# The add of the rotary embedding on POOL in the second half of an attention and mixture-of-experts kernel

**Trace summary.** How to read it: one execution, slowest core, us unless ns; L and a number is a source line. 1 busy time by engine, 2 the same in 40 slices (tenths; PEclk the granted TensorE clock), 3 DMA queues, 4 the chain that set the end, 5 groups by cost and what they waited for, 6 DMA issues and landing times.

```text
span 2219.4 us, 43557 instructions; the slowest of 8 cores (2196.7 to 2219.4 us)
## 1 busy us (share of the span) xinstructions
PE 1953.6 (88%) x17112; PEld 1400.3 (63%) x17112; DVE 1041.0 (47%) x1972; ACT 736.5 (33%) x1429; POOL 242.0 (11%) x352
## 2 busy tenths in 40 slices
PE   3988979998789988996999999999998999599860
PEld 3954436864357855995999998999997444234320
DVE  4567699648999722221222222222222455355644
ACT  1424227975159955331333333333332000000000
POOL 1052200000010000010010101010100000011105
PEclk9999999999899999997999999999999999899985
DMA  9946694348156487978878786878784578999998
GB/s 247 209 102 134 145 112 78 70 70 104 30 107 106 88 262 224 160 145 202 162 146 162 144 168 138 163 144 167 139 171 172 166 260 268 329 316 324 313 315 272
DMA packets 131016, 390.45 MB, mean 176 GB/s; under 512 B 13812, under 2 KB 48116, under 8 KB 123780
## 3 DMA queue, kind: packets, MB, share of 16 engines
q0 software_dynamic: 38880, 172.09, 44.7%
q1 hardware_dynamic: 67524, 142.69, 20.0%
q10 hardware_dynamic: 24416, 72.88, 9.7%
HBM read 449.63 MB, written 130.94 MB: 262 GB/s over the span
## 4 chain that ended last, share of the span: by engine, by line
PE 71%; DMA 15%; DVE 10%; issue 2%; ACT 2%; POOL 0%; SPq 0%; ACTq 0%; POOLq 0%; DVEq 0%
PE pp L707 32%; PE pp L737 11%; DVE cmx L1033 6%; DMA hq<-hid_d 6%; PE pp L509 5%; PE pp L584 4%; PE pp L545 3%; PE pp L571 3%; DMA hid_d<-hst 3%; PE pp L647 3%; PE pp L531 3%; PE pp L689 2%; PE pp L456 2%; DMA w<-w_b 1%; DMA xt<-x 1%
## 5 line engine op out<-in xcount | busy, mean ns | idle before, releaser
L707 PE MATMUL pp<-w,xgT 128*128 x6864 | 801.3, 273 | 1.0 <-DVE rs L1092 1.0
L707 PEld LDWEIGHTS pp<-w,xgT 128*128 128x128 bf16 x6864 | 655.1, 98 | 71.6 <-issue 1.5
L1102 DVE TENSOR_TENSOR hid<-sil,pp 128x256 bf16<-128x256 f32 (+1 forms) x440 | 182.2, 415 | 644.0 <-ACT sil L835 644.0
L737 PE MATMUL pp<-w,hq 128*128 x1716 | 388.3, 389 | 57.7 <-DMA hq<-hid_d 32.1
L1033 DVE TENSOR_REDUCE cmx<-pp 128x1 f32<-128x512 f32 (+3 forms) x640 | 350.6, 601 | 82.5 <-PE pp L545 41.6
L737 PEld LDWEIGHTS pp<-w,hq 128*128 128x128 bf16 x1716 | 169.7, 100 | 276.0 <-issue 87.0
L801 ACT ACTIVATE pt<-pp 128x512 bf16<-128x512 f32 (+3 forms) x640 | 300.3, 539 | 130.6 <-PE pp L587 80.0
L835 ACT ACTIVATE sil<-pp 128x256 f32<-128x256 f32 (+1 forms) x440 | 166.5, 379 | 529.4 <-PE pp L707 528.8
L545 PE MATMUL pp<-ka,qa 128*128 128x512 bf16 (+3 forms) x640 | 221.7, 363 | 38.9 <-DVE cmx L1033 29.2
L584 PE MATMUL pp<-qa,ka 128*128 128x128 bf16 x2176 | 217.2, 220 | 2.1 <-DMA qa<-mr_d 2.1
L1128 DVE TENSOR_TENSOR yac<-yac,pp 128x512 f32<-128x512 f32 x234 | 157.5, 686 | 111.1 <-PE pp L737 109.1
(11 more groups left out here) (112 smaller groups left out, 1278.4 us busy)
## 6 DMA issues: line engine op xcount, KB each, us to landing
w<-w_l POOLq DMA_DIRECT2D x176, 512.0 KB, 17.0
w_b<-w_l POOLq DMA_DIRECT2D x44, 1024.0 KB, 9.6
w<-w_b ACTq DMA_DIRECT2D x34, 1024.0 KB, 13.2
hid_d<-hst SPq DMA_DIRECT2D x110, 256.0 KB, 10.9
hq<-hid_d SPq DMA_DIRECT2D x36, 768.0 KB
hq<-hid_d SPq DMA_DIRECT2D x36, 640.0 KB
y_d<-yac ACTq DMA_DIRECT2D x18, 1024.0 KB, 23.9
w<-w_b SPq DMA_DIRECT2D x10, 1024.0 KB, 32.5
```

Source lines behind the costliest of these rows:

```text
L707: r = e.matmul(pp[:, po:po + 256], xgT[:, k * SLOTS + i * 128:k * SLOTS + (i + 1) * 128], w12[c % 2][k][:, bass.ds(v, 256)], start=k == 0, ...
L737: r = e.matmul(pp[:, bank * 512:(bank + 1) * 512], hq[n_quad % 3][:, ho:ho + 128], w3[s % 2][c][:, bass.ds(v, 512)], start=c == 0, stop=c ...
L1102: e.tensor_tensor(hid[n % 4][:].rearrange("p (j s) -> p j s", j=2)[:, 0:w, :], sil[n % 2][:].rearrange("p (j s) -> p j s", j=2)[:, 0:w, :] ...
```

**Old kernel.**

| | before |
|---|---|
| median of 3 runs | 2237.4 us |
| profiled execution, span of the slowest core | 2219.4 us |
| PE busy | 1953.6 us (88%) |
| DVE busy | 1041.0 us (47%) |
| ACT busy | 736.5 us (33%) |
| POOL busy | 242.0 us (11%) |

**Task.**

```python
xn = _layernorm(x, axis=-1)                  # x is (8, 2048, 1024)
x = x + attn(xn, Wq, Wk, Wv, Wo) + ffn(xn, Wg, W1, W2, W3)

# attn: 16 heads of 64, causal
q = (x @ Wq.T).reshape(B, T, H, Dh); k = ...; v = ...
# rotation of the pairs of queries and keys
x0, x1 = (xr[..., 0], xr[..., 1])
out = jnp.stack([x0 * c - x1 * s, x0 * s + x1 * c], axis=-1)
scores = jnp.einsum('bhqd,bhkd->bhqk', q, k) * scale      # causal mask
attn = jax.nn.softmax(scores, axis=-1)
out = jnp.einsum('bhqk,bhkd->bhqd', attn, v)
return out.transpose(0, 2, 1, 3).reshape(B, T, C) @ Wo.T

# ffn: 8 experts, the 2 best of each row, hidden size 2730
hidden = jax.nn.silu(x @ W1[e].T) * (x @ W2[e].T)
out = sum over the 2 experts of gating * (hidden @ W3[e].T)
```

**Change tried.** In the second half the add of the two products is an instruction of POOL. VectorE writes the products of even blocks into the old pair of tiles and those of odd blocks into a second pair, which lies where the tiles of the probabilities are. TensorE's transposes wait for POOL's semaphore, POOL waits for the products and for the transposes of two blocks before, and VectorE waits for POOL's add of two blocks before. POOL's adds stand between its two groups of casting DMAs. The first half is as before.

```diff
+        t1x = at("t1x", [128, 1024], F32, A_PT)
+        t2x = at("t2x", [128, 1024], F32, A_PT + 4096)
...
+        g_rp = sem("g_rp")
...
                     e.wait_ge(p_qt, 2 * NB)
-                    e.wait_ge(v_rp, 2 * NB)
+                    e.wait_ge(g_rp, NB)
...
                     for _ in range(NC_MID):
                         cast_w3(m)
                         m += 1
+                    for b in range(NB):
+                        e.wait_ge(v_rps, NB + b + 1)
+                        if b >= 2:
+                            e.wait_ge(p_qt, NB + b - 1)
+                        ta, tb = (t1x, t2x) if b % 2 else (t1, t2)
+                        e.tensor_tensor(qkr[b % 2][:], ta[:], tb[:], ALU.add).then_inc(g_rp, 1)
                     e.wait_ge(p_qk, 2 * NB)
                     e.wait_ge(p_v, NB)
...
             def head_transposes(half, b):
                 m = half * NB + b
-                e.wait_ge(v_rp, m + 1)
+                if half == 0:
+                    e.wait_ge(v_rp, m + 1)
+                else:
+                    e.wait_ge(g_rp, b + 1)
...
+                    ta, tb = (t1x, t2x) if half and b % 2 else (t1, t2)
                     pg = ps.rearrange("p (g s f) -> p g s f", g=16, s=2)
-                    tg = t2[:].rearrange("p (g s f) -> p g s f", g=16, s=2)
+                    tg = tb[:].rearrange("p (g s f) -> p g s f", g=16, s=2)
+                    if half == 1 and b == 0:
+                        e.wait_ge(p_pv, GR_HALF)
+                    if half == 1 and b >= 2:
+                        e.wait_ge(g_rp, b - 1)
                     e.wait_ge(p_qk, m + 1)
-                    e.tensor_tensor(t1[:].rearrange("p (g f) -> p g f", g=32),
+                    e.tensor_tensor(ta[:].rearrange("p (g f) -> p g f", g=32),
                                     ps.rearrange("p (g f) -> p g f", g=32), cs, ALU.mult)
...
-                    if m >= 2:
-                        e.wait_ge(p_qt, m - 1)
-                    e.tensor_tensor(qkr[m % 2][:], t1[:], t2[:], ALU.add).then_inc(v_rp, 1)
-                    e.wait_ge(v_rp, m + 1)
+                    if half == 0:
+                        if m >= 2:
+                            e.wait_ge(p_qt, m - 1)
+                        e.tensor_tensor(qkr[m % 2][:], t1[:], t2[:], ALU.add).then_inc(v_rp, 1)
+                        e.wait_ge(v_rp, m + 1)
```

**Forecast.** TensorE was taken to set the pace at 3.9 us a block; waiting for POOL's add makes it 4.6. Fifteen blocks add 10.5 us, the last add 1.2, about 12 us in all: 2249 us, range 2228 to 2266.

**Effect.** Run time went up by 0.78%.

The changed kernel takes 2254.08 us (median of 21 runs, lowest 2229.78) where the kernel before takes 2226.24 us (median of 21, lowest 2215.92). Both medians hold runs in which the cores of one die ran at a lower clock; they are left out of the ratio, which is 1.0078 with a 95% interval of 1.0051 to 1.0106. The kernel is slower by about 17 us (11 to 24). Measured once more, the ratio was 1.0062 (1.0038 to 1.0085), about 14 us.

What follows compares the result with a forecast made beforehand.

Steps and rivals of the forecast that it cites:

- VectorE's freed time is worth nothing: Second-half projection: TensorE sets the pace at 3.9 us a block, so taking the 1.22 us add off VectorE gives nothing back.
- no slack was left between the add and the transposes: Second-half projection: the add ends at 511.12 us and TensorE's transposes start 0.07 us after it.
- The duration of the add: Add on POOL: two to three passes of 0.95 us make 1.9 to 2.85 us, taken as 2.4 us.
- The loop of two blocks: Second-half projection: products 2.52, handover 0.2, add 2.4, transposes' start to matmuls' end 4.08; 9.2 us, or 4.6 a block.
- The sum for this stage: Second-half projection: fifteen blocks add 10.5 us and the exposed add of the last block 1.2 us, about 12 us.
- the stages behind merely shift: Stages after the second-half projection: they shift with its delay of about 12 us.
- The way to slower by over 2%: Second-half projection: TensorE gaps drop its clock to 0.50, matmuls of 3.62 us double, 58 us in all, 2307 us; chance 0.04.
- the 12 us: Whole kernel: about 12 us later, from 10.5 us over fifteen projection blocks and 1.2 us for the last add.

**Why the prediction was right, and what it left out.**

The kernel with the add on POOL was slower by 17 us (11 to 24), measured again by 14 us (8 to 19). The main cause is the latency of the add, which makes 9.9 us of it. On POOL it takes 2.35 us, on VectorE 1.22 us, and TensorE's transposes wait for it. The second projection grew from 67.4 to 77.3 us, 9.9 us, alike on all eight cores (77.1 to 77.4 us). With the transposes ordered one block later and the add still on POOL it took 67.2 us, and the kernel 1.0012 times the time of the kernel before (0.9995 to 1.0029); with the add back on VectorE and all else of the change kept, 67.8 us and 1.0008 (0.9983 to 1.0034).

- That VectorE's freed time is worth nothing: right. VectorE's busy time fell by 20 us and no stage became shorter. The reason given, that TensorE sets the pace at 3.9 us a block, was nearly so: its own work is 3.90 us a block, as the kernel with the later transposes shows, and the kernel before took 3.96 on the mean, since the loop of products, add, transposes and matmuls was already a little longer (7.92 us for two blocks).
- That no slack was left between the add and the transposes: right. In the kernel before the transposes start 0.07 us after the add's end, so every delay of the sum is a delay of TensorE.
- The duration of the add, 2.4 us out of two to three passes of a memset of the same size: right, 2.348 us. The Trainium skill (GPSIMD Engine Reference, Performance versus the Vector engine) has 4497 ns for 2048 elements; half of that, 2.25 us, is an estimate for 1024 elements, and this trace is 0.1 us above it.
- The loop of two blocks, 2.52 + 0.2 + 2.4 + 4.08 = 9.2 us: right, 9.12 us measured. It is why about half of the add's extra 1.13 us shows in each block (0.60 us) and not all of it. Doing the add twice confirmed it: 11.4 us for two blocks once the slower matmuls are taken off.
- The sum for this stage, 15 blocks and the last add, 11.7 us: 9.9 us measured. The price of a block before was taken from one pair of rows, 3.9 us, and it is 3.96; after it is 4.56 and not 4.6. Fifteen times 0.60 is 9.0, and the last add exposes 1.1 more, 10.1 us in all and close to the 9.9 measured.
- That the stages behind merely shift: this is the step that was missed. The adds stand ahead of two casting DMAs in POOL's queue and push them 3 us nearer to the scores. The store of the first maxima then is waited for 8.9 us and not 5.2, and the second store comes 20.8 us after the projection and not 18.5. With POOL still adding and the two casts issued ahead of its last two adds the two were 1.5 us and 18.1 us. With VectorE adding, the wait was 7.1 us with the casts in their old place and 10.1 us with the casts late, and the second store moved from 19.2 to 22.0 us. The delay of 2 to 3 us holds at least up to the eighth of the sixteen stores (121.8 us after the projection, 119.1 with the casts early). Whether it reaches the kernel's end is not shown: the whole scores took 235.9 us, and 232.1 with the casts early, but also 236.0 with the add on VectorE and the casts in their old place.
- The way to slower by over 2%, a fall of the granted clock from the new gaps: it did not come. With gaps of 1.13 us the clock in the stage was 0.99. With the add done twice, gaps of 3.44 us brought it to 0.89 over the stage, with 0.50 (1.2 GHz) right behind the gap, and the block of matmuls there took 5.30 us and not 3.62.

The predicted 2249 us is the kernel's median of then, 2237.4 us of three runs, and 12 us. Twenty-one runs gave a median of 2226.24 us, so it is partly luck that 2249 lies near the measured 2254.08; what can be compared is the 12 us, with 17 us (11 to 24) and again 14 us (8 to 19). The 9.9 us of the projection are shown. With the 2 to 3 us by which the stores come late, if they last to the end, it would be 12 to 13 us, inside both intervals. The rest is not settled: the spans of single cores scatter by more than that, as the two cores with a clock of 0.83 and 0.82 ahead of the change show. In the 12 us two misses partly cancel: the sum for the projection was 1.8 us too high, and the late stores were left out.

**What to carry to other kernels.**

Before work is moved off an engine, see whether that engine ends any wait in the stage, and how much slack its result has for whoever reads it; a slower engine is free only behind slack. Where the chain of dependence closes after two blocks, the added latency shows by half in each block, and one more block of distance between producer and reader hides it whole: here that gave back 10.1 us with the slow add in place. Work that is put into the queue of an engine which also issues DMAs moves those DMAs; look at what they then meet. Here they met a load of 1 MB that a small store stood behind.

**What the runs showed of the hardware that was not expected.**

- POOL's add and VectorE's multiplies ran at the same time without slowing one another. The POOL add from 529.35 to 531.70 us overlaps the multiply from 530.75 us, which took 1.23 us as in the kernel before. The Trainium skill (GPSIMD Engine Reference, Specifications) names contention for VectorE instructions with two SBUF inputs or in a two-port mode; these multiplies read one operand from PSUM, and the trace agrees in that it shows none.
- Two casting DMAs of 1 MB each, issued 0.4 to 0.8 us ahead of the end of a stage in place of 4.2 to 4.6 us, lengthened the wait for one small store of 8 rows that goes out 11.2 us after that end from 7.1 to 10.1 us (with the add on VectorE); issued 10 us ahead of it, in the kernel with the add on POOL, they left 1.5 us in place of 8.9. In each of these kernels the store was done at about the time when a load of two 512 KB tiles, which SyncE issues ahead of it, had landed, or soon after it was issued where the load had landed by then: that load's second tile landed 18.4, 21.5, 11.0 and 20.2 us after the end of the stage on the mean, and what waited for the store went out at 18.3, 21.3, 12.7 and 20.1 us.
- None of TensorE's clock was lost with gaps of 1.13 us at every second block (0.99 in the stage, near the upper level of 2.4 GHz); with gaps of 3.44 us at every second block it was 0.89 over the stage, and 0.50 (1.2 GHz) right behind such a gap. The two kernels differ in the share of idle time as well as in the length of the gaps, so they do not tell which of the two counts.
